# Graph attention kernel: the high half of one head's probabilities moves from ScalarE to VectorE

### What is the reference?

```python
def gat(h, adj, W, a):                       # h (2048, 256), adj (2048, 2048)
    ht = (h @ W).reshape(N, 4, 256).transpose(1, 0, 2)
    src = einsum('hnd,hd->hn', ht, a[:, :256, 0])
    dst = einsum('hnd,hd->hn', ht, a[:, 256:, 0])
    e = leaky_relu(src[:, :, None] + dst[:, None, :], 0.01) + adj[None]
    att = softmax(e, axis=-1)                # (4, 2048, 2048)
    return einsum('hij,hjd->hid', att, ht).mean(axis=0)

def gcn(h, adj, W, b):
    A = (adj != 0)
    return A @ (h @ W + b) / A.sum(axis=0)[:, None]

x = x + gat(relu(layernorm(x)), adj, W0, a0)
x = x + gcn(relu(layernorm(x)), adj, W1, b1)
```

### Which lines change?

For head 3 of each block VectorE writes the high half itself, right before it writes the low half of the same unit, with a `tensor_scalar` multiplication by the inverse row sum; ScalarE skips `high` in slot 1, where the unit of head 3 came up. The high half of head 3 gets a semaphore of its own (`probs_hi3_ready`), and whoever waits for a high half now waits through `wait_high`, which picks the semaphore by head. Buffers, the order of the transfers and the values are the same.

```diff
+        probs_hi3_ready = sem("probs_hi3_ready")
...
+        def wait_high(engine, u):
+
+            if u % HEADS == HEADS - 1:
+                engine.wait_ge(probs_hi3_ready, u // HEADS + 1)
+            else:
+                engine.wait_ge(probs_hi_ready, u // HEADS * (HEADS - 1) + u % HEADS + 1)
...
             def transpose_hi(u, e):
-                sp.wait_ge(probs_hi_ready, u + 1)
+                wait_high(sp, u)
...
             def slot(ib, h, parity):
 
                 u = 4 * ib + h
-                if has(u + 2):
+                if has(u + 2) and h != 1:
                     high(u + 2, 2 * ib + (h + 2) // 2, (h + 2) % 4, parity if h < 2 else 1 - parity)
...
             def low(v, k, h, parity):
 
-                vec.wait_ge(probs_hi_ready, v + 1)
+                if h == HEADS - 1:
+                    vec.wait_ge(rinv_ready, v + 1)
+                    if past(v, 2):
+                        vec.wait_ge(hi_in[h % 2], 16 * k)
+                    nc.vector.tensor_scalar(PA[:, h % 2, :], logits_of(h, parity), rinv[:, h:h + 1], None, ALU.mult)\
+                        .then_inc(probs_hi3_ready, 1)
+                wait_high(vec, v)
```

### What does the profiler show before the change?

One profiled execution on the slowest core, in us unless ns is written; L12 is line 12 of the kernel. 1 busy time (PEld: TensorE's weight loads), 2 busy tenths in 40 slices (PEclk: granted clock), 3 DMA queues, 4 the chain that ended last, 5 costly groups with the idle time before them and its releaser, 6 DMA issues.

```text
span 566.2 us, 7387 instructions
## 1 busy us (share of the span) xinstructions
PE 498.1 (88%) x2754; PEld 286.2 (51%) x2754; DVE 424.8 (75%) x578; ACT 426.3 (75%) x348; POOL 58.5 (10%) x66
## 2 busy tenths in 40 slices
PE   6997889897988889897979897987989699898996
PEld 6843335553555455463646453654545355553443
DVE  6559779797979798978979797979797976631111
ACT  3476979999989798989888988989898886321111
POOL 3100000010101101010101010110101010001222
PEclk7799999998999898998989997999899899999999
DMA  8027346999999999999999999999999999998911
GB/s 313 14 76 297 73 76 129 220 204 231 222 203 222 202 236 205 228 208 222 200 221 196 229 210 215 219 196 233 198 232 201 225 195 222 201 239 207 171 65 38
DMA packets 301316, 108.94 MB, mean 192 GB/s; under 512 B 284736, under 2 KB 297424, under 8 KB 298720
## 3 DMA queue, kind: packets, MB, share of 16 engines
q1 hardware_dynamic: 301248, 108.45, 91.9%
q10 hardware_dynamic: 32, 0.01, 0.0%
HBM read 30.81 MB, written 6.32 MB: 66 GB/s over the span
## 4 chain that ended last, share of the span: by engine, by line
DMA 28%; DVE 21%; ACT 18%; PE 16%; issue 11%; SPq 5%; POOLq 0%; ACTq 0%; DVEq 0%
DMA probs_hi_t<-probs_hi 18%; ACT probs_hi L572 9%; DVE probs_lo L1023 8%; DVE logits L1014 6%; DMA x<-in_x 6%; PE ps_leaky L846 4%; PE ps_q L773 4%; ACT logits L564 4%; ACT ps_leaky L556 3%; PE ps_q L761 3%; SPq L320 2%; DMA mask_t<-mask_t 2%; SPq L335 2%; PE ps_leaky L684 1%; DVE x L1039 1%
## 5 line engine op out<-in xcount | busy, mean ns | idle before, releaser
L773 PE MATMUL ps_q<-h_w_split,probs_hi_t 128*128 128x512 f16 x1024 | 247.1, 397 | 48.3 <-DMA probs_hi_t<-probs_hi 46.9
L773 PEld LDWEIGHTS ps_q<-h_w_split,probs_hi_t 128*128 128x128 f16 x1024 | 102.3, 102 | 171.7 <-DMA probs_hi_t<-probs_hi 51.3
L782 PE MATMUL ps_q<-h_w_split,probs_lo_t 128*128 128x256 f16 x1024 | 122.3, 273 | 0.8 <-DMA probs_lo_t<-probs_lo 0.8
L782 PEld LDWEIGHTS ps_q<-h_w_split,probs_lo_t 128*128 128x128 f16 x1024 | 100.0, 98 | 25.3 <-DMA probs_lo_t<-probs_lo 2.4
L1023 DVE SCALAR_TENSOR_TENSOR probs_lo<-logits,small,probs_hi 128x2048 f16<-128x2048 f32 x48 | 112.7, 2348 | 0.0
L1014 DVE CUSTOM_DVE_ANT_0 logits<-logits,adj_rows 128x2048 f32<-128x2048 f32 x48 | 109.2, 2276 | 0.0
L572 ACT ACTIVATE probs_hi<-logits,small 128x2048 f16<-128x2048 f32 x48 | 95.7, 1993 | 15.7 <-DMA probs_hi_t<-probs_hi 15.7
L564 ACT ACTIVATE logits<-logits,small 128x2048 f32<-128x2048 f32 x48 | 95.7, 1995 | 10.4 <-DVE small L1014 10.3
L556 ACT ACTIVATE logits<-dst_rows,src_bias 128x2048 f32<-128x2048 f32 x47 | 93.8, 1996 | 9.5 <-DVE probs_lo L1023 9.4
L448 POOL TENSOR_SCALAR small<-small 128x1 f32<-128x1 f32 x16 | 30.8, 1926 | 442.1 <-DVE small L1050 442.1
L846 PE MATMUL ps_leaky<-hidden_split,mask_t 128*128 128x512 f16 x224 | 49.3, 379 | 1.1 <-DVE out_rows L1169 1.1
(11 more groups left out here) (112 smaller groups left out, 339.5 us busy)
## 6 DMA issues: line engine op xcount, KB each, us to landing
adj_rows<-in_adj SPq DMA_DIRECT2D x16, 1024.0 KB, 6.6
dst_rows<-dst_scratch SPq DMA_DIRECT2D x4, 1024.0 KB, 5.8
x_all<-in_x SPq DMA_DIRECT2D x4, 512.0 KB, 6.8
x<-in_x SPq DMA_DIRECT2D x16, 128.0 KB, 2.9
x_scratch<-x SPq DMA_DIRECT2D x16, 128.0 KB, 2.2
out<-out_rows SPq DMA_DIRECT2D x16, 128.0 KB, 1.7
hidden_scratch<-hidden SPq DMA_DIRECT2D x15, 128.0 KB, 2.3
hidden_in<-hidden_scratch SPq DMA_DIRECT2D x2, 768.0 KB, 5.5
```

Of the source, the lines that this page charges most:

```text
L773: last = nc.tensor.matmul(ACC[parity][:, :], TA[:, e, b, :], H[:, h, b, :], start=(h == 0 and b == 0), stop=False)
L782: last = nc.tensor.matmul(ACC[parity][:, F:2 * F], TB[:, e, b, :], H[:, h, b, 0:F], start=False, stop=(h == HEADS - 1 and b == NB - 1))
```

### What were the times without the change?

| | before |
|---|---|
| median of three runs | 563.47 us |
| profiled execution, its own time | 568.01 us |
| span of the profile | 566.2 us |
| TensorE busy | 498.1 us, 88% |
| VectorE busy | 424.8 us, 75% |
| ScalarE busy | 426.3 us, 75% |
| mean granted TensorE clock | 0.957 |
| DMA queue q1, share of 16 engines' span | 91.9% |

### What did the forecast say?

The prediction took one in-order DMA queue to set the pace. A late transfer of head 3's high half would cost a net 1.6 us a block, times 15 blocks 24 us, giving 587 us, range 570 to 605.

### Did it help?

Run time went up by 4.0%.

The changed kernel takes 587.47 us (median of four runs, 586.75 to 587.92). The kernel before took 563.85 us over all its runs (four, 562.63 to 568.47). The medians differ by 23.6 us. The ratio over all runs, which need not be the quotient of the medians, is 1.0402, with a 95% interval of 1.0342 to 1.0462: 4.0% slower, or 22.7 us.

What follows compares the result with a forecast made beforehand.

Steps and rivals of the forecast that it cites:

- What bounds the loop: In the block loop, about 120 to 490 us: one in-order DMA queue sets the pace, one block every 26 us.
- The size: At head 3's high-half transfer: issued 2.85 us later, queue dry some 2 us, net 1.6 us a block, 24 us.
- ScalarE gains nothing: On ScalarE ahead of the leaky sum: the about 2 us taken away become more idle time.
- The duration on VectorE: The added operation ahead of head 3's low half takes 1.2 to 1.3 us; 2.3 us at the low half's pace.
- VectorE's pause can hold the new work: In x1_sum, VectorE's one real pause per block, 3.3 us, can hold the added operation at either duration.
- The other side: Queue backlog at 225.4 bridges the gap and ScalarE's freed time helps: about 562 us; faster 0.06, within 0.3% 0.08.

### Why was the prediction right?

The forecast was 587 us with a range of 570 to 605, and slower with a chance of 0.86; 587.47 us were measured, 4.0% above the kernel before. The main cause: VectorE makes the high half of head 3 only right before the low half of that head, so its transposing transfer is issued 2.3 us later on average over 15 blocks (7.97 us instead of 5.67 after the start of `x1_sum`, VectorE's sum of the residual rows). The single in-order DMA queue, the pace of the loop, runs dry meanwhile, for 1.87 us in the block that was looked at, and has too little slack to win it back. Adding the full delay to the kernel before, with ScalarE still making every high half, cost 1.0415; the change itself cost 1.0402.

- **What bounds the loop.** The forecast took the DMA queue as the pace, and it held. The queue was busy for 520 us before and 517 us after, for the same 108.45 MB, while the span grew from 566.2 to 586.0 us. Over seven kernels, from 566 to 604 us of span, its busy time stayed between 512 and 520 us. That alone would fit any cause that starves the queue; what shows the queue's feed to be the cause is that the kernel before, made only to issue this one transfer 3.35 us later, with no work added, lost 6.9%. TensorE waited directly for the late half in just two of 15 blocks, for 1.12 and 0.95 us.
- **The size.** The forecast was a delay of 2.85 us, a gap of some 2 us and a net loss of 1.6 us in each of 15 blocks, 24 us in all. In the two blocks set side by side the delay was 7.81 - 4.89 = 2.92 us and the gap 1.87 us; over 15 blocks the delay was 2.3 us, so the block from which the forecast was read had a longer one than most. The net loss was 23.6 / 15 = 1.57 us by the medians and 1.5 by the ratio. The starts of `x1_sum` in the two profiled executions say the same of the place: 15 blocks took 500.7 - 113.3 = 387.4 us before and 520.4 - 112.5 = 407.9 us after, so the whole 20 us between these two executions arose in the block loop. That the net loss a block was put at 1.6 rather than 2 was a guess at how much the queue wins back; that the total came within 1 us is in part luck.
- **ScalarE gains nothing.** It held. ScalarE lost 2 us of work a block, and its wait in front of the leaky sum grew from 8.1 to 26.3 us in ten blocks. With the delay kept and the work left on ScalarE the ratio was 1.0415, against 1.0402.
- **The duration on VectorE.** The forecast of 1.2 to 1.3 us, from the 1.22 us of a like operation with an 8-bit result, held: 1.28 us with a float16 result and a scale per row. The Trainium skill, "VectorE: DVE Perf Modes", section "The perf-mode tier table", gives 1227 ns for a `tensor_scalar` over 2048 float32 elements in SBUF; the 1.28 us of this trace agree with it within 0.05 us.
- **The step that held only in part: VectorE's pause can hold the new work.** With a like operation alone added to the kernel before, and the high half not waiting for it, the kernel took 574.29 us against 567.4, ratio 1.0111. The pause did take up the work on VectorE: 19.3 us in nine waits from 200 to 460 us instead of 32.8 in ten. But it comes after the low half of head 3, so it did not spare that half, whose own transfer SyncE then stood idle for, 0.63 us a block against 0.10. In the changed kernel the pause hardly shrank (3.2 us against 3.3), since the rows it waits for come through the same delayed queue. The miss left the sum untouched, because there the late high half holds the queue's later transfers back anyway: after it and the two stores, SyncE issued the low half at 264.85, with the low half ready at 261.31 + 2.35 = 263.66.
- **The other side.** Level or faster was forecast for a queue with enough backlog to bridge the delay. There was some: with this transfer issued 1.25 us later and nothing added but a VectorE operation of 0.14 us the ratio was 1.0115, and with 3.35 us it was 1.0685; by these figures about 0.8 us are nearly free. The change, at 2.3 us, was past that reserve.

Moving the same VectorE operation ahead of `x1_sum`, to where the pause is, brought the kernel back to 571.67 us against 567.4, ratio 1.0058: where the work stands, and not on which engine, made 3.4 of the 4.0 points. The remaining 0.6, 3.3 us, agrees with what SyncE lost ahead of the low half of head 2, which the operation pushed back: 8.4 us over 14 blocks against 5.3. This last part was read from the trace and not tested by itself.

### What carries over to other kernels?

When one in-order queue sets the pace, price a change by when each of its inputs becomes ready, compared with when the queue would have taken it, and only then by what the change does to busy times: here 2 us off one engine were worth nothing measurable, 1.3 us onto another cost little beyond the lateness they caused, and 2.3 us of lateness at one issue cost 1.5 us in every block. Work that an engine's pause takes up is hidden from that engine's total, but if it stands behind the pause, it still delays every result up to the next one. If the busy share of the queue times the span stays constant while the span grows, look for the microsecond in which the queue has nothing to do, and for what its issuing engine waits there; the constant by itself names no cause.

### What was not expected of the hardware?

- The time that a transposing issue keeps SyncE seems to tell the backlog of the queue. The same transfer of head 3's high half held SyncE for 1.8 to 4.0 us in the 15 blocks before (3.35 us in the block shown) and for 1.76 to 1.93 us in 13 of 15 blocks of the changed kernel, where it met an empty queue. The 5.69 us of the issue behind the 1 MB load may be of this kind. So a long issue need not be work of SyncE, and a short one is a warning.
- The queue reacts like a reserve and not in proportion: with this one transfer issued later and no work moved, 1.25 us cost 0.4 us a block and 3.35 us cost 2.6 us.
- TensorE fell to half its full clock in some stretches after a wait for the high halves, in both kernels: granted clock 0.50 from 214 to 216 us before, behind a wait of 2.09 us, and 0.50 from 250 to 252 us after, behind a wait of 2.84 us; that is the lower of its two levels, 1.2 GHz. The mean clock went from 0.957 to 0.943 and the large matmuls from 397 to 407 ns on average, 8.2 us of busy time in all. Whether part of the 23.6 us is owed to the clock by itself was not tried. It can't be the main part: a run of the changed kernel with a mean granted clock of 0.950 took 586.75 us, while a run of the kernel before with 0.951 took 570.44 us (the two runs are of different series), and SyncE's waits for TensorE from 200 to 460 us were 1.2 us in all, against 3.9 us before.
